# Decoder layer: biases added by products, first norm folded into a centred projection, key softmax closed a step ahead

### Which function is being tuned?

```python
def _L0_attn_ref(x, Wq, bq, Wk, bk, Wv, bv, Wo, bo, ln_g, ln_b):
    b, n, c = x.shape                                 # H = 16 heads of D = 16
    q = x @ Wq.T + bq
    k = x @ Wk.T + bk
    v = x @ Wv.T + bv
    split = lambda z: z.reshape(b, n, H, D).transpose(0, 2, 1, 3)
    q, k, v = (split(q), split(k), split(v))
    q = jax.nn.softmax(q, axis=-1)
    k = jax.nn.softmax(k, axis=-2)
    state = jnp.einsum('bhnd,bhne->bhde', k, v)
    out = jnp.einsum('bhnd,bhde->bhne', q, state)
    out = out.transpose(0, 2, 1, 3).reshape(b, n, c)
    mu = out.mean(-1, keepdims=True)
    var = out.var(-1, keepdims=True)
    out = (out - mu) * jax.lax.rsqrt(var + EPS) * ln_g + ln_b
    return out @ Wo.T + bo

def _L0_xattn_ref(memory, query, seq_mask, b):
...
    Q = _split_heads(query, H) * depth ** (-0.5)      # 8 heads of 32
    k_mem, v_mem = jnp.split(memory, 2, axis=2)
...
    logits = jnp.einsum('bhqd,bhkd->bhqk', Q, K) + b[0]
    mask = seq_mask.astype(jnp.float32)[:, None, None, :]
    logits = logits + -1e+30 * (1.0 - mask)
    weights = jax.nn.softmax(logits, axis=-1)
    out = jnp.einsum('bhqk,bhkd->bhqd', weights, V)
...

def _L0_ffn_ref(x, router_w, up_w, down_w):
...
    routing_weights = jax.nn.softmax(router_logits, axis=-1)
    topk_weights, topk_indices = jax.lax.top_k(routing_weights, K)      # 4 of 8 experts
    topk_weights = topk_weights / jnp.sum(topk_weights, axis=-1, keepdims=True)
    h = jnp.einsum('bsd,edh->bseh', x, up_w)                            # H = 1024
    h = jax.nn.gelu(h)
    expert_outputs = jnp.einsum('bseh,ehd->bsed', h, down_w)
...

# x: (4, 1024, 256) f32, ctx_2048: (4, 77, 512) f32
x = _layernorm(x + _L0_attn_ref(x, ...))
x = _layernorm(x + _L0_xattn_ref(ctx_2048, x, mask, b))
x = _layernorm(x + _L0_ffn_ref(x, router_w, up_w, down_w))
```

### What was edited?

Six things are done. (1) The bias of the queries is added by one more matmul into the same PSUM bank: ones (128x128, bf16) times a tile bq16 that holds the bias as three bf16 rows. The query maximum and the subtraction then read PSUM directly, and the bank is freed by the subtraction. (2) The scalar bias of the context logits is put into three more rows of the mask tile mbf, which becomes 128 partitions high, as does the tile of ones beside it; the operation that shifted the maxima is gone. (3) The mean over the first norm is taken out of the projection's weights once at the start (woT is centred by a product with ones), and the factor 1/deviation is applied to the projected tile in the operation that adds the residual; the norm of Z as a pass of its own is gone. (4) In the step of a batch's last tile (finishing), no longer in the closing step, the key maxima are found, spread and subtracted and the keys exponentiated. (5) The state products stay in the closing step but stand on PE before the context values of the tile in flight, and the state is built by DVE before the value shares. (6) ACT has the key exponentials behind its copies of x2 and the exponentials of the logits, not ahead of them.

```diff
--- before
+++ after
...
@@ -347,13 +355,16 @@
         vx = sb("vx", [P, FCH, SPAN_MAX, XD + 1])
         mint = sb("mint", [1, KEYS], I32)
         mrow = sb("mrow", [1, KEYS])
-        mbf = sb("mbf", [1, XPC, KEYS], BF16)
-        one16 = sb("one16", [1, P], BF16)
+        mbf = sb("mbf", [P, XPC, KEYS], BF16)
+        one16 = sb("one16", [P, P], BF16)
+        bq16 = sb("bq16", [P, C], BF16)
         pr = sb("pr", [P, XH, KEYS])
         pT = sb("pT", [P, FCH, P])
         rw = sb("rw", [P, CC, EXP])
         gb = sb("gb", [P, 2, CC])
         bcol = sb("bcol", [P, 1])
+        bpart = sb("bpart", [P, 4])
+        bhalf = sb("bhalf", [P, 2], BF16)
         kmx = sb("kmx", [P, C])
         kdiag = sb("kdiag", [P, CC, P])
         km2 = sb("km2", [P, CC])
@@ -366,7 +377,6 @@
         ve = sb("ve", [P, 3, 4])
         rstd = sb("rstd", [P, 3, 4])
         xm = sb("xm", [P, 2, XH])
-        xmb = sb("xmb", [P, 2, XH])
         xr8 = sb("xr8", [P, 2, XH])
         L = sb("L", [P, TB, EXP])
         lm = sb("lm", [P, TB])
@@ -707,6 +719,7 @@
             pool.iota(slots_init[:, :, 0:1].rearrange("p s w -> p (s w)"), pattern=[[1, INIT_SLOTS]], base=0, channel_multiplier=INIT_SLOTS).then_inc(slots_made, 1)
             done(pool.memset(nhalf[:, :], -0.5))
             done(pool.memset(one16[:, :], 1.0))
+            done(pool.memset(mbf[:, :, :], 1.0))
             done(pool.memset(vx[:, :, :, :], 0.0))
             for c, (h0, h1) in enumerate(SPAN):
                 col = vx[:, c, 0:h1 - h0, XD]
@@ -764,10 +777,12 @@
                 pool.wait_ge(mask_loaded, 16 * (b + 1))
                 pool.tensor_scalar(mrow[:, :], mint[:, :], -1.0, 1.0, ALU.mult, ALU.add).then_inc(mask_step, 1)
                 pool.wait_ge(mask_step, b + 1)
+                if b == 0:
+                    pool.wait_ge(context_bias, CONTEXT_BIAS_STEPS)
                 if b >= 1:
                     pool.wait_ge(big_ready, BIG["lg", TB * b - 1] + 1)
                 for h in range(XPC):
-                    ins = pool.tensor_scalar(mbf[:, h, :], mrow[:, :], MASKED, None, ALU.mult)
+                    ins = pool.tensor_scalar(mbf[0:1, h, :], mrow[:, :], MASKED, None, ALU.mult)
                 ins.then_inc(mask_ready, 1)
 
             def scatter(b, half, at, n):
@@ -943,24 +958,24 @@
                     if i == 0 and 0 <= b < B:
                         shares(b, half)
                 if a is not None:
-                    act.wait_ge(qs_ready, a + 1)
+                    act.wait_ge(big_free, BIG["qkv", a] + 1)
                     act.activation(Q[:, a % TB, :], Q[:, a % TB, :], ACT.Exp).then_inc(qe_ready, 1)
                 if split_piece(s) is not None:
                     split_high(split_piece(s))
                 if c3 is not None:
                     copy_probs("pa", c3)
                     copy_probs("pb", c3)
-                b = closing(s)
+                if c4 is not None:
+                    high_rows(c4)
+                    copy_turned(x2T, "x2", c4)
+                if c2 is not None and s < MIX0 - 1:
+                    exp_logits(c2)
+                b = finishing(s)
                 if b is not None:
                     for q in range(KG):
                         act.wait_ge(ks_ready, KG * b + q + 1)
                         at = slice(q * TB // KG, (q + 1) * TB // KG)
                         act.activation(K[:, at, :], K[:, at, :], ACT.Exp).then_inc(ke_ready, 1)
-                if c4 is not None:
-                    high_rows(c4)
-                    copy_turned(x2T, "x2", c4)
-                if c2 is not None and s < MIX0 - 1:
-                    exp_logits(c2)
                 if square_piece(s) is not None:
                     square_sum(square_piece(s))
 
@@ -1016,12 +1031,59 @@
 
             for c in range(CC):
                 dve.tensor_scalar(kdiag[:, c, :], ones[:, :], gb[:, 1, c:c + 1], None, ALU.mult).then_inc(lnbb_ready, 1)
+            def query_bias_rows():
+
+                bq_ = bias[:, 0:C]
+                rest, high, mid = X1[:, 0, :], X2[:, 0, 0:P].bitcast(BF16), X2[:, 0, P:C].bitcast(BF16)
+                dve.tensor_copy(high, bq_).then_inc(query_bias, 1)
+                dve.wait_ge(query_bias, 1)
+                dve.tensor_tensor(rest, bq_, high, ALU.subtract).then_inc(query_bias, 1)
+                dve.wait_ge(query_bias, 2)
+                dve.tensor_copy(mid, rest).then_inc(query_bias, 1)
+                dve.tensor_scalar(bq16[:, :], high, ident[:, 0:1], None, ALU.mult).then_inc(query_bias, 1)
+                dve.wait_ge(query_bias, 4)
+                dve.tensor_tensor(rest, rest, mid, ALU.subtract).then_inc(query_bias, 1)
+                dve.scalar_tensor_tensor(out=bq16[:, :], in0=mid, scalar=ident[:, 1:2], in1=bq16[:, :], op0=ALU.mult, op1=ALU.add).then_inc(query_bias, 1)
+                dve.wait_ge(query_bias, 6)
+                dve.scalar_tensor_tensor(out=bq16[:, :], in0=rest, scalar=ident[:, 2:3], in1=bq16[:, :], op0=ALU.mult, op1=ALU.add).then_inc(query_bias, 1)
+
+            def context_bias_rows():
+
+                high, mid = bhalf[:, 0:1], bhalf[:, 1:2]
+                rest, sum1, sum2, sum3 = (bpart[:, i:i + 1] for i in range(4))
+                n = [0]
+
+                def done(ins):
+                    n[0] += 1
+                    ins.then_inc(context_bias, 1)
+                    dve.wait_ge(context_bias, n[0])
+
+                done(dve.tensor_copy(high, bcol[:, :]))
+                done(dve.tensor_tensor(rest, bcol[:, :], high, ALU.subtract))
+                done(dve.tensor_copy(mid, rest))
+                done(dve.tensor_tensor(sum1, high, ident[:, 1:2], ALU.mult))
+                done(dve.scalar_tensor_tensor(out=sum2, in0=mid, scalar=ident[:, 2:3], in1=sum1, op0=ALU.mult, op1=ALU.add))
+                done(dve.tensor_tensor(rest, rest, mid, ALU.subtract))
+                done(dve.scalar_tensor_tensor(out=sum3, in0=rest, scalar=ident[:, 3:4], in1=sum2, op0=ALU.mult, op1=ALU.add))
+                dve.wait_ge(consts, MASK_MADE)
+                done(dve.tensor_scalar(mbf[:, :, :], mbf[:, :, :], sum3, None, ALU.mult))
+                assert n[0] == CONTEXT_BIAS_STEPS
+
+            query_bias_rows()
             for c in range(CC):
                 cv = small_wait(("cv", c))
                 dve.tensor_tensor(cvec[:, c * P:(c + 1) * P], cv[:, 0:P], cvec[:, c * P:(c + 1) * P], ALU.add).then_inc(sm_free, 1)
 
             for c in range(CC):
                 dve.tensor_scalar(woT[:, c, :], woT[:, c, :], gb[:, 0, c:c + 1], None, ALU.mult).then_inc(woT_ready, 1)
+
+            def center_projection():
+
+                mean = small_wait(("wm",))
+                for c in range(CC):
+                    dve.wait_ge(woT_ready, c + 1)
+                    ins = dve.scalar_tensor_tensor(out=woT[:, c, :], in0=mean[:, 0:C], scalar=-1.0 / C, in1=woT[:, c, :], op0=ALU.mult, op1=ALU.add)
+                ins.then_inc(sm_free, 1)
 
             def scale(n):
                 at = k["wpow"][:, n:n + 1]
@@ -1064,10 +1126,8 @@
                 i = g % TB
                 src = big_bank(("qkv", g))
                 dve.wait_ge(big_ready, BIG["qkv", g] + 1)
-                dve.tensor_tensor(Q[:, i, :], src[:, 2 * C:3 * C], bias[:, 0:C], ALU.add).then_inc(big_free, 1)
-                q3 = Q[:, i, :].rearrange("p (h d) -> p h d", h=LH)
-                dve.wait_ge(big_free, BIG["qkv", g] + 1)
-                dve.tensor_reduce(qm[:, g % 2, :], q3, AX_X, ALU.max).then_inc(qm_ready, 1)
+                new = src[:, 2 * C:3 * C].rearrange("p (h d) -> p h d", h=LH)
+                dve.tensor_reduce(qm[:, g % 2, :], new, AX_X, ALU.max).then_inc(qm_ready, 1)
                 dve.wait_ge(kv_ready, 2 * g + 1)
                 if i == 0:
                     dve.tensor_copy(kmx[:, :], K[:, i, :]).then_inc(kmx_ready, 1)
@@ -1075,7 +1135,8 @@
                     dve.wait_ge(kmx_ready, g)
                     dve.tensor_tensor(kmx[:, :], kmx[:, :], K[:, i, :], ALU.max).then_inc(kmx_ready, 1)
                 dve.wait_ge(qm_ready, g + 1)
-                dve.tensor_tensor(q3, q3, qm[:, g % 2, :].unsqueeze(2).to_broadcast([P, LH, LD]), ALU.subtract).then_inc(qs_ready, 1)
+                dve.tensor_tensor(Q[:, i, :].rearrange("p (h d) -> p h d", h=LH), new, qm[:, g % 2, :].unsqueeze(2).to_broadcast([P, LH, LD]), ALU.subtract
+                                  ).then_inc(big_free, 1)
 
             def key_maximum(b):
                 km = small_wait(("km", b))
@@ -1090,6 +1151,8 @@
                 dve.tensor_tensor(kmx[:, :], kb[:, 0:C], bk_, ALU.add).then_inc(sm_free, 1)
                 dve.wait_ge(sm_free, SM["kb", b] + 1)
                 dve.tensor_tensor(kmx[:, :], kmx[:, :], bk_, ALU.subtract).then_inc(kdown_ready, 1)
+
+            def lower_keys(b):
                 dve.wait_ge(kdown_ready, b + 1)
                 for q in range(KG):
                     at = slice(q * TB // KG, (q + 1) * TB // KG)
@@ -1312,7 +1375,9 @@
```

(103 more changed lines are left out.)

14 lines of the change are left out of this document (9 added, 5 removed).

### Where does the old version spend its time?

The page is one execution under the profiler, slowest core; times in us unless marked ns, Lnnn a source line. Parts: engine busy times, 40 slices in busy tenths (PEclk is TensorE's granted clock), DMA queues, the critical chain, the costliest instruction groups (busy, mean ns, idle before and its releaser), DMA issues.

```text
span 1256.1 us, 27061 instructions
## 1 busy us (share of the span) xinstructions
PE 1096.2 (87%) x8572; PEld 904.3 (72%) x8572; DVE 764.7 (61%) x1863; ACT 495.2 (39%) x913; POOL 645.5 (51%) x736
## 2 busy tenths in 40 slices
PE   6568977878887699988899999999999999999960
PEld 3345665656655488877788888888888888888750
DVE  2667978987897687754844444444444444444326
ACT  3754534544343255553233333333333333333214
POOL 3012317756673777766775455555555555554324
PEclk9878979979896799998999999999999999999985
DMA  6421223222212333433444654555544445563326
GB/s 176 154 91 59 93 75 104 74 65 80 77 38 64 72 62 76 71 64 68 65 76 77 134 85 77 77 77 77 77 77 77 77 77 77 77 77 60 64 55 243
DMA packets 163039, 105.07 MB, mean 84 GB/s; under 512 B 107596, under 2 KB 153856, under 8 KB 162656
## 3 DMA queue, kind: packets, MB, share of 16 engines
q1 hardware_dynamic: 132896, 67.67, 21.4%
q0 software_dynamic: 30016, 35.68, 19.7%
HBM read 51.91 MB, written 36.04 MB: 70 GB/s over the span
## 4 chain that ended last, share of the span: by engine, by line
PE 65%; DVE 15%; POOL 9%; issue 5%; DMA 3%; ACT 3%; SPq 0%; POOLq 0%; ACTq 0%; DVEq 0%
PE big L1663 25%; PE big L1682 13%; PE trans L1682 11%; PE big L1705 3%; POOL slot_records L779 3%; PE big L1604 2%; PE small L1751 2%; PE small L1615 2%; POOL early_sums L809 2%; PE trans L1533 2%; POOL rstd L755 1%; PE small L1583 1%; PE big L1707 1%; DVE stat L1047 1%; DVE w_down L1043 1%
## 5 line engine op out<-in xcount | busy, mean ns | idle before, releaser
L1663 PE MATMUL big<-xgT,w_up 128*128 128x256 f16 (+1 forms) x3456 | 408.0, 267 | 12.7 <-DMA xgT<-xg 10.1
L1663 PEld LDWEIGHTS big<-xgT,w_up 128*128 x3456 | 324.7, 98 | 55.9 <-issue 16.4
L902 ACT ACTIVATE h<-big,up_scale 128x512 f32<-128x512 f32 x270 | 185.5, 687 | 451.4 <-PE big L1663 437.6
L1296 DVE TENSOR_SCALAR hh<-h,h_scale 128x512 f16<-128x512 f32 x270 | 133.8, 496 | 312.5 <-ACT h L902 310.8
L809 POOL DMA_INDIRECT token_sums<-y,rec x99 | 163.2, 1649 | 244.5 <-ACT y L910 223.5
L1682 PE MATMUL big<-w_down,hh 128*128 x1264 | 216.8, 274 | 2.8 <-DVE hl L1298 2.5
L1298 DVE SCALAR_TENSOR_TENSOR hl<-h,h_scale,hh 128x512 f16<-128x512 f32 x270 | 203.0, 752 | 9.6
L1682 PE MATMUL big<-w_down,hl 128*128 x632 | 173.0, 274 | 0.0
L1682 PE MATMUL trans<-w_down,hh 128*128 x896 | 152.8, 273 | 2.6 <-DVE hl L1298 2.4
L779 POOL DMA_INDIRECT slot_records<-recs,posi x128 | 130.2, 1017 | 35.3 <-issue 33.6
L1682 PEld LDWEIGHTS big<-w_down,hh 128*128 128x128 f16 x1264 | 123.2, 98 | 20.8 <-issue 3.8
(11 more groups left out here) (249 smaller groups left out, 1512.4 us busy)
## 6 DMA issues: line engine op xcount, KB each, us to landing
w_down<-in_L_ffn_up_w_dram SPq DMA_DIRECT2D x8, 1024.0 KB, 5.0
w_down<-in_L_ffn_down_w_dram SPq DMA_DIRECT2D x7, 1024.0 KB, 5.7
XA<-in_x_dram SPq DMA_DIRECT2D x32, 128.0 KB, 2.6
XRES<-in_x_dram SPq DMA_DIRECT2D x32, 128.0 KB, 2.4
token_rows<-XR SPq DMA_DIRECT2D x32, 128.0 KB, 1.8
sums<-token_sums SPq DMA_DIRECT2D x8, 512.0 KB, 7.2
out_dram<-sums SPq DMA_DIRECT2D x8, 512.0 KB, 2.6
xgT<-xg SPq DMA_TRANSPOSE x135
```

The source lines that it names most:

```text
L902: act.activation(h[:, i % H_RING, :], psu[up_bank(i)], ACT.Gelu_apprx_tanh, scale=k["up_scale"][:, t:t + 1]).then_inc(gelu_ready, 1)
L1296: dve.tensor_scalar(hh[:, i % HALF_RING, :], h[:, i % H_RING, :], k["h_scale"][:, t:t + 1], None, ALU.mult).then_inc(hh_ready, 1)
L1663: ins = pe.matmul(psu[up_bank(i)][:, j * size(t):(j + 1) * size(t)], w[:, ws, c, m:m + P], xgT[:, t % 2, xs * CC + c, 0:size(t)], start=(n ...
```

### How long did it take before?

| | |
|---|---|
| time, median of 3 runs | 1266.06 us (1258.21 to 1266.71) |
| profiled execution: span | 1256.1 us |
| PE (TensorE matmul) busy | 1096.2 us, 87% of the span |
| DVE (VectorE) busy | 764.7 us, 61% |
| POOL (GpSimd) busy | 645.5 us, 51% |
| ACT (ScalarE) busy | 495.2 us, 39% |
| chain that ended last, by engine | PE 65%, DVE 15%, POOL 9%, issue 5%, DMA 3%, ACT 3% |
| first expert product (start) | 422.99 us |

### What did the forecast say?

PE and DVE were taken to share the limit in the first 413 us, PE tighter in plain steps, DVE in steps with a weight piece or routing. Sum: 1266 - 10 - 14 + 3.5, about 1245 us, range 1231 to 1260.

### Did it help?

Change in run time: -2.6%.

| | time, median | ratio to the kernel before (95% interval) |
|---|---|---|
| kernel before | 1264.49 us (1258.21 to 1266.71, 4 runs) | |
| changed kernel | 1231.35 us (1229.88 to 1232.09, 4 runs) | 0.9736 (0.9705 to 0.9767) |

The change makes the kernel 33.1 us faster, 2.6%. The runs of the kernel before lie further apart than those of the changed one, and its profiled execution (1256.1 us) was one of its quickest, so the two profiled executions stand only 26 us apart.

What follows compares the result with a forecast made beforehand.

Steps and rivals of the forecast that it cites:

- The closing gains 14 us: At four batch closings, PE's wait before the product spreading the key maxima goes: 3.5 us each, 14 us.
- in return: At the closings, DVE's idle time behind the state products (3.47 us) can be used for some 4 us of moved work.
- Three operations taken off DVE: Norm of Z (423 ns), bias add on Q (413) and small shift (295) leave DVE; about 10 us gained.
- the share that was let through: Of 1.1 us per tile saved on DVE, 0.7 us counts in 14 steps with a weight piece or routing.
- The query bias by a product: An added bias product per tile costs PE about 0.25 us, in ten PE-bound steps 2.5 us.
- Nothing was put down for the mask tile: The sum has no term for the taller mask tile; the mask product's 0.30 us only served to size the bias product.
- The terms can be summed: Gains of 10 and 14 us and costs of 3.5 us were added up from 1266 to about 1245 us.
- The mixed stretch: From 413 to about 578 us PE is busy 96.38 of 100 us, the chain runs through POOL; no gain counted.
- set-up: Added set-up was claimed to cost about 1 us.

### Why was the prediction right in direction, and where it fell short?

The prediction said 1245 us, in a range from 1231 to 1260, faster by over 1% with a chance of 0.70; 1231.35 us were measured, inside the range by 0.35 us only. It forecast 21 us of gain against the first median, 1266 us; 33.1 us came (1264.49 to 1231.35). That the time fell into the range is luck in part, as the larger steps below were off in both directions.

**The main cause** is the moved closing of each batch together with the new place of the state products. With the whole closing put back into the changed kernel it took 1247.2 us, 15.9 us more. With the state products alone put back behind values and routing it took 1243.1 us, so 11.8 us hang on their place and the 4.1 us between these two kernels on the early maxima. No run has the new place with the maxima left in the closing step, so this split holds in this order only. Two more parts come next, each measured by taking it out of the changed kernel: the mask product of 128 rows in place of one (10.4 us) and the query bias by a product (11.6 us). The folded norm gave 2.8 us. (The changed kernel was timed in an earlier round than these; by the ratios to the kernel before, which was timed in each round, they would be 2.6 to 3.4 us larger, 6.1 us for the norm.) The four, taken from the medians, add up to 40.7 us, more than the 33.1 us of the whole, so they overlap in what they save. On the kernel before, the same parts alone gave 4.8, 5.3, -0.9 and 1.8 us by their ratios, 11.0 us in all, a third of the whole; the last two cannot be told from nothing.

Step by step:

- *The closing gains 14 us, because PE no longer waits before the product that spreads the key maxima.* The size was near, with 15.9 us; the reason was mostly another, so the size agrees by luck in part. That wait did go, from 11.1 us in three closings to 1.3 us. But a new one came that the prediction did not have: at the start of the same closing steps PE now stood for ACT's copy of the turned Z, which has the key exponentials ahead of it, 10.9 us in three waits. These waits, each of 3.1 to 4.2 us, stand in the traces of the kernels whose exponentials were moved ahead, and they are gone with the whole closing put back. Moving the maxima was worth 4.1 us only. The larger part was where the state products stand: in the changed kernel they follow the logits at once and take 3.87 us at full clock while DVE is busy, and with their place put back they took 5.33 us, with DVE idle 3.61 us behind them. In all DVE waited behind them 18.8 us before, 5.9 us in the changed kernel and 16.4 us with the place put back. The prediction had named that idle time but only as something to be used "in return" for the moved work. This alone is no gain that holds anywhere: with the closing alone moved on the kernel before, the products took 3.84 us and DVE waited 7.4 us, and the kernel became 4.8 us faster only.
- *Three operations taken off DVE, 1.1 us per tile, are worth about 10 us.* Two were tried by themselves. The norm of Z gave 2.8 us for its 13.5 us of busy time, close to the share that was let through (0.7 of 1.1 us in 14 of 32 tiles, 28%, or 3.8 us). The prediction left out that the sum behind the projection grows by the scaling, 480 for 414 ns, 2.1 us in 32 tiles. The bias add gave 11.6 us for 13.2 us. The prediction used one share for all. The shift of the context logits was never tried alone, nor was ACT's new order, so their parts stay open.
- *The query bias by a product costs PE about 0.25 us per tile, 2.5 us.* This step failed. In the changed kernel the chain put 0.11 to 0.12 us on the product, and the whole exchange of the DVE pass for the product was worth 11.6 us. The maximum now reads the products' result directly instead of a sum that DVE writes first, which shortens the way from the product to the heads out of the state; that this is what makes the part so large is not shown.
- *Nothing was put down for the mask tile made 128 partitions high.* This term was missing: 5.3 us alone, 10.4 us in company. A product of one row between full ones had a pause of about 0.45 us ahead of its weight load (28.8 us of idle time before 64 loads, 4.7 us in the changed kernel), and the logits of a tile took 1.87 us with it and 1.46 us without. The 0.41 us in 32 tiles are 13 us of PE's time. The row was in the trace: the prediction took the 0.30 us of the product and did not look at what stood before it.
- *The terms can be summed.* This failed too. Alone on the kernel before, the moved closing gave 4.8 us (0.9962, interval to 0.9985), in company 15.9 us. What the traces show of the reason is the clock of PE: with the closing alone moved, the plain stretches behind two closings were 1.8 and 2.9 us longer than before, at a clock of 0.94 for 1.00 and 0.91 for 0.94, and in the one traced run with the query bias alone two tiles lost 5.9 us at a clock of 0.76 and 0.65 for 1.00. In these traces a saving on one engine was given back by PE's slower products. That the clock is the difference, or all of it, is not shown; no run held it fixed.
- *The mixed stretch gives nothing, and set-up costs about 1 us.* Both held: tiles 24 to 31 took 113.5 us before (435.14 to 548.66) and 113.3 us after (410.02 to 523.36), and the first query products started at 18.87 us for 17.62 us.

The clock behaved as the Trainium skill describes it ("TensorE: Matmul & The Clock Gate", Part 1: The HAM clock gate): the engine's clock has two levels, and pauses of the engine bring the lower one. The trace agrees: in the closing step before, PE was busy for 0.74 us between 160 and 165 us, and from 165 to 169 us the granted clock was 0.50, the level of 1.2 GHz, with the logits product at 1.24 us for 0.69 us at full clock.

### What carries over to other kernels?

Where two engines take turns in setting the end, price a change by taking its parts out of the finished version as well as by adding them to the old one: the same part was worth 4.8 us and 15.9 us here. Put long independent products of an engine where the other one is busy anyway, right behind work that has kept the clock up. Look at the idle time in front of small products, not only at their length: rows of zeros under a one-row product made this kernel 5.3 us faster. When work is moved a step ahead, look for what stands behind it there: here the key exponentials moved in front of a copy that PE waits for, and three waits of 3.3 to 3.9 us came with them.

### What did the runs show of the hardware?

- A bf16 product with one row between f32 products of 128 rows has an idle time of about 0.45 us before its weight load (28.8 us before 64 loads), and with 128 rows, the other rows zeros, 0.08 us (5.0 us before 64). The product itself takes as long with either (a mean of 306 ns with 128 rows and 312 ns with one). The Trainium skill ("TensorEngine Tiling (Array Packing)", Tiling Modes) says that changing the tiling mode drains the engine; the pause fits that, but no run here shows in which mode the one-row product ran.
- The bias product of 128 rows and 256 columns lasted 273 ns by itself, yet only 0.11 to 0.12 us of it stood in the chain, because it overlaps the product before it.
- The mean granted clock of the profiled executions was 0.939 before (1256.1 us) and 0.950 after (1230.1 us); the execution with the query bias alone had 0.932 (1265.7 us).
- The kernel before scattered over 1255.6 to 1269.3 us, the changed kernel over 1229.9 to 1232.1 us. The scatter goes with the clock: of the 45 runs of the kernel before that were timed beside the experiments, the 16 under 1260 us had a mean granted clock of 0.938 to 0.941, and the 13 above 1264 us one of 0.929 to 0.934. Where in the kernel the slower runs lost it is not shown, as only one execution was traced.
